# Exponentials of the attention scores: one per key chunk in place of one per two chunks

**Profile.** One profiled execution on the slowest core, in us unless ns is written; L12 is line 12 of the kernel. 1 busy time (PEld: TensorE's weight loads), 2 busy tenths in 40 slices (PEclk: granted clock), 3 DMA queues, 4 the chain that ended last, 5 costly groups with the idle time before them and its releaser, 6 DMA issues.

```text
span 5037.4 us, 31333 instructions; the slowest of 8 cores (5003.6 to 5037.4 us)
## 1 busy us (share of the span) xinstructions
PE 2658.1 (53%) x9296; PEld 841.9 (17%) x9296; DVE 1551.7 (31%) x2164; ACT 1128.2 (22%) x605; POOL 10.1 (0%) x16
## 2 busy tenths in 40 slices
PE   4776555555555655576755555555555433333333
PEld 2332111111111111232211111111111111111111
DVE  2343122122122222344222222222222245554444
ACT  0000333333333333000033333333333200000000
POOL 0000000000000000000000000000000000000000
PEclk9788555655655665788756665656656666666666
DMA  5001000000000000200000000000000122222222
GB/s 101 17 17 17 0 0 0 17 0 0 17 0 0 17 0 0 67 17 17 17 0 0 17 0 0 17 0 0 17 0 0 31 79 87 85 87 84 89 84 82
DMA packets 52826, 136.90 MB, mean 27 GB/s; under 512 B 7479, under 2 KB 7614, under 8 KB 52670
## 3 DMA queue, kind: packets, MB, share of 16 engines
q1 hardware_dynamic: 42206, 117.59, 6.5%
q0 software_dynamic: 10464, 17.32, 2.2%
HBM read 101.87 MB, written 50.33 MB: 30 GB/s over the span
## 4 chain that ended last, share of the span: by engine, by line
PE 44%; ACT 22%; DVE 22%; issue 6%; DMA 4%; DVEq 1%; ACTq 1%; SPq 0%; another core or an unknown queue 0%; POOL 0%; POOLq 0%
PE ps L325 12%; ACT xn_tok L447 10%; ACT pt_sb L447 10%; PE psB L427 10%; DVE xn_fm L483 8%; PE ps L463 6%; PE ps L466 4%; PE ps L868 3%; PE psB L523 3%; PE ps L489 2%; DVE xn_fm L481 2%; DMA xst<-z_scr 1%; DVE k_sb L900 1%; DVE pt_sb L257 1%; DVE pt_sb L668 1%
## 5 line engine op out<-in xcount | busy, mean ns | idle before, releaser
L427 PE MATMUL psB<-q_sb,k_sb 64*128 64x512 bf16 x1024 | 537.8, 537 | 779.8 <-ACTq L167 739.0
L447 ACT ACTIVATE pt_sb<-psB,cst_sb 128x2048 bf16<-128x2048 f32 x256 | 526.6, 2057 | 1350.1 <-PE psB L431 1350.1
L481 DVE COPY xn_fm<-ps 1x1024 f32<-1x1024 f32 x64 | 78.0, 1219 | 2157.0 <-PE ps L466 2157.0
L447 ACT ACTIVATE xn_tok<-psB,cst_sb 128x2048 bf16<-128x2048 f32 x256 | 526.6, 2057 | 578.3 <-PE psB L431 578.3
L431 PE MATMUL psB<-q_sb,k_sb 64*128 64x512 bf16 x1024 | 546.1, 546 | 0.0
L483 DVE RECIPROCAL xn_fm<-xn_fm 1x1024 f32<-1x1024 f32 x64 | 418.6, 6541 | 5.0
L489 PE MATMUL ps<-xn_fm,ones_sb 1*64 1x512 f32 x128 | 123.8, 1068 | 519.7 <-DVEq L167 519.7
L325 PE MATMUL ps<-xn_fm,arena 128*128 128x512 bf16 x1536 | 365.6, 403 | 27.2 <-DMA blrow_bf<-blrow 16.4
L427 PEld LDWEIGHTS psB<-q_sb,k_sb 64*128 64x128 bf16 x1024 | 96.9, 99 | 1514.1 <-issue 1513.5
L463 PE MATMUL ps<-xn_tok,vt_sb 128*65 128x512 bf16 x512 | 290.5, 567 | 92.9 <-ACTq L167 92.9
L463 PE MATMUL ps<-pt_sb,vt_sb 128*65 128x512 bf16 x512 | 297.1, 580 | 0.0
(11 more groups left out here) (144 smaller groups left out, 2276.3 us busy)
## 6 DMA issues: line engine op xcount, KB each, us to landing
xst<-x SPq DMA_DIRECT2D x32, 512.0 KB, 6.1
z_scr<-xst SPq DMA_DIRECT2D x64, 256.0 KB, 3.4
xst<-z_scr SPq DMA_DIRECT2D x64, 256.0 KB, 5.1
k_sb<-x SPq DMA_DIRECT2D x32, 512.0 KB, 7.9
x_scr<-q_sb SPq DMA_DIRECT2D x32, 512.0 KB, 2.6
k_sb<-x_scr SPq DMA_DIRECT2D x32, 512.0 KB, 5.4
out<-q_sb SPq DMA_DIRECT2D x32, 512.0 KB, 2.6
arena<-wq POOLq DMA_DIRECT2D x2, 2048.0 KB, 21.3
```

Source lines behind the costliest of these rows:

```text
L427: t.matmul(stb[pk][:, 0:512], k_sb[0:64, j, tkc * 128:(tkc + 1) * 128], q_sb[0:64, j, qb:qb + SLT], start=True, stop=True, tile_position=( ...
L447: return sc.activation(ptw[P % 2], psB[:, 0:2048], AF.Exp, bias=cst[:, 1:2], scale=cst[:, 0:1])
L481: v.tensor_copy(den_sb[0:1, :], av2[64:65, :])
```

**Timings so far.**

| | before |
|---|---|
| measured time | 5018.2 us (5017.0 to 5019.39) |
| the profiled execution's own time | 5038.95 us |
| span of the profiled core | 5037.4 us |
| TensorE matmul busy | 2658.1 us (53%), 9296 matmuls |
| VectorE busy | 1551.7 us (31%) |
| ScalarE busy | 1128.2 us (22%), 605 instructions |
| exponentials | 512 of 2057 ns (two groups of 256, by output buffer) |
| chain that ended last | PE 44%, ACT 22%, DVE 22%, issue 6%, DMA 4% |
| granted clock, 600 to 2150 us | 0.60 of full speed |

**Task.**

```python
def attn(x, ...):                      # 16 heads of 64, T = 2048, E = 1024
    q = heads(x @ Wq + bq)
    k = heads((x @ Wk + bk) @ Wl + bl)
    v = heads((x @ Wv + bv) @ Wl + bl)
    p = softmax(einsum('bhqd,bhkd->bhqk', q, k) / 8)
    return merge(einsum('bhqk,bhkd->bhqd', p, v)) @ Wo + bo

x = x + layernorm(attn(layernorm(x)))
x = x + layernorm(ffn(layernorm(x)))   # dense + rank-16 shared and routed parts
```

**Patch.** PSUM is declared as three tensors in place of two: `ps1` (scores of even chunks) and `psT` (scores of odd chunks, and the transposes of phases A and C) take the place of the halves of `psB`. Each chunk gets an exponential of its own, 1024 columns wide. The scores of chunk t wait for the exponential of chunk t-2, which read the same half. The exponentials land in four buffers of 1024 columns, the same memory as before; the one of chunk t waits for the V matmuls of chunk t-4. The V matmuls of chunk t wait for that chunk's exponential. The order on TensorE, the number of matmuls and the lag of three chunks stay.

```diff
--- before.py
+++ after.py
@@ -141,9 +141,8 @@
         lg_sb = xth[0:6, 0:512]
         w_fm = xth[0:6, 512:1024]
 
-        psB = ctx.enter_context(nc.psum_tensor("psB", [128, 2048], F32))
-        ps1 = psB
-        psTb = psB.bitcast(BF16).reshape([128, 4096])
+        ps1 = ctx.enter_context(nc.psum_tensor("ps1", [128, 1024], F32))
+        psT = ctx.enter_context(nc.psum_tensor("psT", [128, 2048], BF16))
         ps2 = ctx.enter_context(nc.psum_tensor("ps2", [128, 2048], F32))
 
         class Sem:
@@ -291,7 +290,7 @@
                     Q["V"].append(fa)
                     va = inc("V", sV)
                     bank = "p%d" % (tt % 2)
-                    tp = psTb[:, 2048 + (tt % 2) * 1024:2048 + (tt % 2 + 1) * 1024]
+                    tp = psT[:, (tt % 2) * 1024:(tt % 2 + 1) * 1024]
                     Q["T"].append(lambda t, v=va: t.wait_ge(sV.h, v))
                     wait_bank("T", bank)
                     def ftr(t, tp=tp, tt=tt):
@@ -391,16 +390,21 @@
         stB = {"wo_done": 0, "zdma": 0, "zevT": 0}
 
         def emit_phase_B(seq):
-            stb = [psB[:, 0:1024], psB[:, 1024:2048]]
+            psTf = psT.bitcast(F32).reshape([128, 1024])
+            stb = [ps1[:, 0:1024], psTf[:, 0:1024]]
             av2 = ps2[:, 0:1024]
             drb = [ps2[:, 1024:1536], ps2[:, 1536:2048]]
-            ptw = [pt_sb.reshape([128, 2048])[:], xnt_flat[:, 1024:3072]]
-
-            def pslot(tkc, h):
-                s = tkc % 4
+            ptfl = pt_sb.reshape([128, 2048])
+
+            def pwide(s):
+                if s < 2:
+                    return ptfl[:, s * 1024:(s + 1) * 1024]
+                return xnt_flat[:, (s - 1) * 1024:s * 1024]
+
+            def pslot(s, h):
                 if s < 2:
                     return pt_sb[:, s, h, :]
-                o = 1024 + (s - 2) * 1024 + h * SLT
+                o = (s - 1) * 1024 + h * SLT
                 return xnt_flat[:, o:o + SLT]
             exp_done = {}
             av_done = {}
@@ -414,9 +418,9 @@
 
                     def emit_qk(tkc):
                         pk = tkc % 2
-                        P = tkc // 2
-                        wk_ = (j, P - 1) if P >= 1 else \
-                            ((j - 1, 7) if j > 0 else (7, 7))
+                        pp = tkc % 4
+                        wk_ = (j, tkc - 2) if tkc >= 2 else \
+                            ((j - 1, 14 + tkc) if j > 0 else (7, 14 + tkc))
                         we = exp_done.get(wk_)
                         def fqk(t, j=j, tkc=tkc, qb=qb, pk=pk, we=we,
                                 wz=stB["zevT"]):
@@ -435,25 +439,21 @@
                                             tile_position=(64, 0))
                         Q["T"].append(fqk)
                         qk_done = inc("T", sT)
-                        if tkc % 2 == 1:
-                            wav_t = 2 * P - 3
-                            wav = av_done.get((j, wav_t)) if wav_t >= 0 else \
-                                av_done.get((j - 1, 16 + wav_t) if j > 0
-                                            else (7, 16 + wav_t))
-                            def fexp(sc, P=P, qk=qk_done, wav=wav):
-                                sc.wait_ge(sT.h, qk)
-                                if wav is not None:
-                                    sc.wait_ge(sT.h, wav)
-                                return sc.activation(ptw[P % 2],
-                                                     psB[:, 0:2048],
-                                                     AF.Exp, bias=cst[:, 1:2],
-                                                     scale=cst[:, 0:1])
-                            Q["S"].append(fexp)
-                            exp_done[(j, P)] = inc("S", sS)
+                        wav = av_done.get((j, tkc - 4)) if tkc >= 4 else \
+                            av_done.get((j - 1, 12 + tkc) if j > 0 else (7, 12 + tkc))
+                        def fexp(sc, tkc=tkc, pk=pk, pp=pp, qk=qk_done, wav=wav):
+                            sc.wait_ge(sT.h, qk)
+                            if wav is not None:
+                                sc.wait_ge(sT.h, wav)
+                            return sc.activation(pwide(pp), stb[pk][:, 0:1024],
+                                                 AF.Exp, bias=cst[:, 1:2],
+                                                 scale=cst[:, 0:1])
+                        Q["S"].append(fexp)
+                        exp_done[(j, tkc)] = inc("S", sS)
 
                     def emit_av(tkc):
                         pp = tkc % 4
-                        ed = exp_done[(j, tkc // 2)]
+                        ed = exp_done[(j, tkc)]
                         wat = attn_done.get(j - 1 if j >= 1 else 7)
                         def fav(t, j=j, tkc=tkc, pp=pp, ed=ed,
                                 avA=avA, avB=avB, wat=wat):
@@ -461,10 +461,10 @@
                             if tkc == 0 and wat is not None:
                                 t.wait_ge(sV.h, wat)
                             t.matmul(avA[0:65, :], vt_sb[:, tkc, j, 0:65],
-                                     pslot(tkc, 0),
+                                     pslot(pp, 0),
                                      start=(tkc == 0), stop=(tkc == 15))
                             return t.matmul(avB[0:65, :], vt_sb[:, tkc, j, 65:130],
-                                            pslot(tkc, 1),
+                                            pslot(pp, 1),
                                             start=(tkc == 0), stop=(tkc == 15))
                         Q["T"].append(fav)
                         av_done[(j, tkc)] = inc("T", sT)
@@ -550,7 +550,7 @@
         def emit_phase_C(cw):
             ztp = [ps1[:, 0:1024], ps2[:, 1024:2048]]
             ztp_keys = [("zA",), ("zB",)]
-            tp_bf = [psTb[:, 2048:3072], psTb[:, 3072:4096]]
+            tp_bf = [psT[:, 0:1024], psT[:, 1024:2048]]
             ha_ps = ps2[:, 0:512]
             b7 = ps2[:, 512:1024]
             y_banks = [ps2[:, 0:512], ps2[:, 512:1024]]
```

**Effect.** Faster: a run takes 13.7% less time than it did.

The kernel after takes 4334.96 us (median, 4329.49 to 4352.41) against 5026.54 us for the kernel before on the same chips (5016.66 to 5046.6): a ratio of 0.863, 95% interval 0.861 to 0.865, or some 690 us less. The median lies within the range forecast and 67 us above the time forecast. Now and then an execution falls into a slower state of the chip, with a lower granted clock on one die (4411.6 us for one of the kernel after); the times, ranges and ratios from here on are of the other executions.

A forecast was written before the change was run, and what follows sets the result against it. Phase B was taken to be bound by TensorE at the low clock (1.53 us a chunk), by ScalarE at the high one (about 1.3 us); 64 head pairs, each 11.7 us less, save 750 us, giving 4268 us, range 4180 to 4350.

The forecast's parts named there:

- The mechanism: Phase B: TensorE and ScalarE take turns, 4.53 us for two chunks; the change runs one chunk's exponential under the other's matmuls.
- the strongest rival: Whole kernel: a higher granted clock, not overlap, gave the gain; named only with the experiments, with no size or chance forecast.
- TensorE's own work for a chunk is then the limit, 1.53 us: Phase B after the change, low clock: TensorE sets the pace, 1.53 us from one chunk's scores to the next.
- The exponential of 1024 columns: ScalarE in phase B: estimated at 1.13 us from 206 ns for 4 columns and 2.06 us for 2048.
- The distance at the high clock: Phase B after the change, high clock: ScalarE limits, at about 1.3 us a chunk.
- The head pair after: Phase B after the change: a head pair comes to 33 to 35 us, say 34.4.
- The head pair before: Phase B before the change: a head pair takes 46.1 us.
- the window of 816 us: Kernel before: 816 us hold 136 exponentials, that is 17 head pairs, and two output projections of 16.1 us each.
- 64 x 11.7 us: Phase B: each of 64 head pairs gets 11.7 us shorter, 750 us in all.
- The drop: Whole kernel: 750 us less, with phases A and C keeping their work and order.
- The way to end slower: Phase B: a 1024-column exponential with hand-over costs over 2.2 us, about 5190 us in all; chance of slower by over 2%: 0.01.

**Why the prediction was right, and which terms were off.**

**The mechanism was right: the gain comes from overlap.** The forecast was that TensorE and ScalarE took turns on one block of PSUM, and that a half for each chunk lets the exponential of one run under the matmuls of the other. The step for two chunks went from 4.53 or 3.65 us to 2.83, and of the 704 us between the profiled spans 701 lie between the first and the last exponential of the two sequences, 639 of them in these steps. With the narrow exponentials kept and both new overlaps taken away the kernel took 5396 us, slower than the 5025 us of the kernel before on the same chip. With the early start of the even chunk's exponential kept, but the scores released by the pair again, it took 4656 us. With the early release of each half kept, but the exponentials started by the pair again, it took 4745 us. So the main cause is that neither engine waits for a whole pair any more; the early start alone is worth 369 us, the early release alone 280, and both together 690.

**The clock is the strongest rival, and a part, not the cause.** The forecast did not price it. The granted clock between 600 and 1600 us rose from 0.58 to 0.79. With three matmuls whose results nobody uses put into TensorE's waits, the kernel before had 0.79 there too and took 4808 us: 217 us less, not 690. With only the scores released early the clock stayed at 0.57 and the kernel was still 280 us faster. A higher clock helped the old order, since the matmuls between two exponentials stood on its path (3.65 against 4.53 us a step); in the new order a step took 2.8 us in 417 of 448 cases at either level. That holds because the clock rose within most head pairs: at 1.2 GHz throughout, TensorE's 1.53 us a chunk would have come to bind, by an estimate from 1.53 and 1.415 us at most 0.12 us for 13 chunks of 64 head pairs, 100 us. No run shows that case by itself.

**The step that failed: "TensorE's own work for a chunk is then the limit, 1.53 us", at the low clock.** ScalarE set the pace at either clock, 1.415 us from one exponential to the next. TensorE is slower than that only at 1.2 GHz. It begins a head pair ahead: in a stretch at 1.2 GHz the third chunk's scores were done 0.85 us before their exponential began and the sixth's 0.50 us, 0.12 us less a chunk. There the clock rose to 2.4 GHz, before that head start was used up. Nowhere behind the first exponential of a head pair did one start less than 0.45 us after its scores were done. When the exponential raised its semaphore itself, in place of a drain behind it, ScalarE's distance fell to 1.09 us and the kernel to 4126 us. Then TensorE's 1.53 us did bind, in 115 of 960 distances.

**Terms that were off in size.** The exponential of 1024 columns was put at 1.13 us from a square root of 4 columns (206 ns) and the wide one (2057 ns); it took 1.203. The two widths give 854 ns for 1024 columns, 0.834 ns each, and 349 ns that do not depend on the width: the small square root was no measure of that. The page "ScalarE: Activation LUTs" of the Trainium skill, section "What ACT_TABLE_LOAD costs", gives 280 ns + 0.833 ns a column for an activation with the bias as a pointer operand, and 93 ns more for each further one; with scale and bias as pointers, as here, that is an estimate of 1226 and 2079 ns. The traces agree on the slope and lie 23 and 22 ns lower. The distance at the high clock was forecast as 1.3 us a chunk and measured 1.415. The head pair after was put at 34.4 us and was 34.1, and that is in part luck: the pace was put 0.12 us a chunk too slow for the low clock and 0.12 us too fast for the high one, and 34.4 was chosen between the 35 and 33 us that these gave. The head pair before was put at 46.1 us and was 45.3. Two terms made that: the window of 816 us was 5.5 us longer than the 17 head pairs and two output projections that it was taken for (733.16 to 1543.70 us, from first exponential to first exponential), and a block's output projection costs 18 us of time, not only the 16.1 us for which its matmuls are busy. So 64 x 11.7 us should have been 56 x 11.2 and, for the last head pair of each block with the output projection behind it, 8 x 10.0 (63.6 us before, 53.7 after), 707 us in all. In the profiled spans phase C and the gap between the sequences were 16 us longer and the start 19 us earlier. The drop was forecast as 750 us and measured at 692.

**The way to end slower** asked for 2.2 us for a narrow exponential with its hand-over; it was 1.42 us, far off, as the chance of 0.01 had it.

**What to carry to other kernels.**

Where two engines alternate on one buffer that takes all the PSUM left for it, halve the buffer and the instruction, and count both ends: let the reader start on the first half, and release that half by itself. Here the first alone gave 369 us and the second alone 280, of 690 together. Then see which chain sets the new distance (here the 1.20 us exponential with 0.21 us behind it) before pricing the engine that looked full. Take an instruction's fixed cost from two widths of the same instruction, not from a small one of another kind.

**What the runs showed of the hardware that was not expected.**

- Three matmuls of 512 columns whose results nobody uses, put into waits of 1.4 to 1.8 us, raised the granted clock from 0.58 to 0.79 in the window and took 4.3% off the kernel. With longer waits (steps of 5.10 us) it fell to 0.54.
- A drain that raises the semaphore behind each exponential cost more than the 0.21 us that the profile shows as idle. Without it exponentials of 1.20 us started 1.09 us apart in place of 1.415, 0.33 us less, and the kernel took 4126 us in place of 4335. Back-to-back activations overlap by about 93 ns, states the page "ScalarE: Activation LUTs" of the Trainium skill, section "What ACT_TABLE_LOAD costs"; the kernel without these drains agrees, with 0.11 us.
- In the kernel after, about one exponential in 32 started 1.70 us behind the one before it in place of 1.415, at 1.2 and at 2.4 GHz alike, with its scores done 1.34 us or more before. The reason is open.
- With more overlap of the two engines the clock need not rise: with only the scores released early TensorE was busy for 644.73 of 1000 us, more than after the change (573.22), at a granted 0.57. Part of that busy time is that the same matmuls take longer at the lower clock (0.60 against 0.37 us for a score matmul).
